# Adjacency layer on one core: x in two transfers, the blocks of out in one, shorter loops

### What is the reference?

```python
# x [8192, 64], adj [8192, 8192] (mostly zeros, stored dense), float32
h = jnp.maximum(_layernorm(x, axis=-1), 0.0)
Ax = adj @ h
outer = 0.01 * jnp.sum(h * Ax, axis=1, keepdims=True)
return x + (1.0 - 0.1 * h - outer)
```

### What was edited?

Quarter 0 of x is still a transfer of its own, and quarters 1 to 3 become one. Row tile 4 alone is loaded in halves, the first half on a semaphore of its own (`early_loaded`), which ScalarE waits for ahead of the weights of row tile 4; row tiles 5 to 7 are loaded whole, when their slot has been used in full. VectorE's first four row tiles go into its loop. TensorE's loop has a body of two row tiles (before: four). Of the last eight row tiles, number 62 lands in three parts instead of halves, number 63 in four as before. The seven blocks of out go in one transfer when row tile 55 is finished, the first six rows per partition of the last block in one when row tile 61 is; GpSimd waits at the end for the stores. Constants of the semaphore waits follow.

```diff
@@ -52,7 +52,8 @@
 
     PIECES = [piece_columns(u)[1] for u in range(NP)]
     HALVES = [sum(PIECES[:3]), sum(PIECES[3:])]
-    TAIL = [HALVES] * (2 * SLOTS - 1) + [[sum(PIECES[:2]), sum(PIECES[2:4]), PIECES[4], PIECES[5]]]
+    THIRDS = [sum(PIECES[:2]), sum(PIECES[2:4]), sum(PIECES[4:])]
+    TAIL = [HALVES] * (2 * SLOTS - 2) + [THIRDS, THIRDS[:2] + PIECES[4:]]
     TAIL_LOADS = [[(sum(widths[:i]), w) for i, w in enumerate(widths)] for widths in TAIL]
     NW = NT - len(TAIL)
 
@@ -94,7 +95,9 @@
             b = BANKS - TB + n % TB
             return gram[:, b * BANK:(b + 1) * BANK]
 
-        x_loaded = [sem(f"x_loaded{q}") for q in range(NQ)]
+
+        x_loaded = [sem("x_loaded_first"), sem("x_loaded_rest")]
+        early_loaded = sem("early_loaded")
         adj_loaded = [sem(f"adj_loaded{s}") for s in range(SLOTS)]
 
         piece_loaded = [[sem(f"piece_loaded{k}_{j}") for j in range(max(len(TAIL[k]), len(TAIL[k + SLOTS])))]
@@ -125,25 +128,23 @@
 
         @block.sync
         def _(sp):
-            def load(b, r, first=0, end=N):
-                sp.dma_start(adj_rows[:, r % SLOTS, first:end],
-                             adj_v[b, r, :, first:end]).then_inc(adj_loaded[r % SLOTS], 16)
+            def load(b, r):
+                sp.dma_start(adj_rows[:, r % SLOTS, :], adj_v[b, r, :, :]).then_inc(adj_loaded[r % SLOTS], 16)
 
             def slot_used(b, r, pieces):
 
                 sp.wait_ge(gram_used, (b * RB + (r // SLOTS - 1)) * RP + (r % SLOTS * NP + pieces))
 
-            for q in range(NQ):
-                sp.dma_start(base[:, q * QB:(q + 1) * QB, :], x_v[:, q * QB:(q + 1) * QB, :]).then_inc(x_loaded[q], 16)
+            sp.dma_start(base[:, 0:QB, :], x_v[:, 0:QB, :]).then_inc(x_loaded[0], 16)
+            sp.dma_start(base[:, QB:NB, :], x_v[:, QB:NB, :]).then_inc(x_loaded[1], 16)
             for r in range(SLOTS):
                 load(0, r)
-            for r in range(SLOTS, 2 * SLOTS):
-
-                slot_used(0, r, NP // 2)
-                load(0, r, 0, HC)
-                slot_used(0, r, NP)
-                load(0, r, HC, N)
-            for r in range(2 * SLOTS, R):
+
+            slot_used(0, SLOTS, NP // 2)
+            sp.dma_start(adj_rows[:, 0, 0:HC], adj_v[0, SLOTS, :, 0:HC]).then_inc(early_loaded, 16)
+            slot_used(0, SLOTS, NP)
+            sp.dma_start(adj_rows[:, 0, HC:N], adj_v[0, SLOTS, :, HC:N]).then_inc(adj_loaded[0], 16)
+            for r in range(SLOTS + 1, R):
                 slot_used(0, r, NP)
                 load(0, r)
             with sp.Fori(1, NB - 1) as b:
@@ -161,13 +162,10 @@
                                      adj_v[NB - 1, r, :, c:c + w]).then_inc(piece_loaded[r % SLOTS][j], 16)
 
 
-            for b in range(NB - 1):
-                sp.wait_ge(out_ready, (b + 1) * R)
-                sp.dma_start(out_v[:, b, :], base[:, b, :]).then_inc(stored, 16)
-            for first, end in ((0, R - 4), (R - 4, R - 2)):
-                sp.wait_ge(out_ready, NT - R + end)
-                sp.dma_start(out_v[:, NB - 1, first * D:end * D],
-                             base[:, NB - 1, first * D:end * D]).then_inc(stored, 16)
+            sp.wait_ge(out_ready, NT - R)
+            sp.dma_start(out_v[:, 0:NB - 1, :], base[:, 0:NB - 1, :]).then_inc(stored, 16)
+            sp.wait_ge(out_ready, NT - 2)
+            sp.dma_start(out_v[:, NB - 1, 0:(R - 2) * D], base[:, NB - 1, 0:(R - 2) * D]).then_inc(stored, 16)
 
         @block.gpsimd
         def _(pool):
@@ -184,6 +182,7 @@
                 pool.wait_ge(decay_ready, q + 1)
                 b_q = base[:, q * QB:(q + 1) * QB, :].rearrange("p b (r d) -> p (b r) d", r=R)
                 nc.gpsimd.tensor_tensor(b_q, b_q, h[:, q, :, :], ALU.add).then_inc(base_ready, 1)
+            pool.wait_ge(stored, 16 * 4)
 
         @block.vector
         def _(dve):
@@ -200,7 +199,8 @@
 
             def centre(q):
                 x_q = base[:, q * QB:(q + 1) * QB, :].rearrange("p b (r d) -> p (b r) d", r=R)
-                dve.wait_ge(x_loaded[q], 16)
+                if q < len(x_loaded):
+                    dve.wait_ge(x_loaded[q], 16)
                 chain(nc.vector.reduce_sum(total[:, q, :], x_q, AX.X))
                 nc.vector.scalar_tensor_tensor(out=h[:, q, :, :], in0=over_features(total[:, q, :]), scalar=1.0 / D,
                                                in1=x_q, op0=ALU.mult, op1=ALU.subtract).then_inc(centred, 1)
@@ -255,13 +255,10 @@
                     c, w = piece_columns(u)
                     sum_columns(k, c, w, partial[:, i * SLOTS + k, u:u + 1]).then_inc(gram_used, 1)
 
-            for k in range(SLOTS):
-                dve.wait_ge(adj_loaded[k], 16)
-                sum_row_tile(0, k)
-            with dve.Fori(1, NI - 2) as i:
+
+            with dve.Fori(0, NI - 2) as i:
                 for k in range(SLOTS):
-
-                    dve.wait_ge(adj_loaded[k], i * 16 + 32)
+                    dve.wait_ge(adj_loaded[k], i * 16 + 16)
                     sum_row_tile(i, k)
 
             def piece_landed(k, c):
@@ -326,7 +323,7 @@
 
             def buffer_free(i, m):
 
-                pe.wait_ge(gram_used, i * RP + (m - 2))
+                pe.wait_ge(gram_used, i * (2 * NP) + (m - 2))
 
             def second_half(i, k):
                 for u in range(NP // 2, NP):
@@ -334,19 +331,20 @@
                     gram_piece(k, u)
 
             def first_half(i, k):
-                pe.wait_ge(weights_ready, i * SLOTS + (k + 1))
+                pe.wait_ge(weights_ready, i * 2 + (k + 1))
                 for u in range(NP // 2):
                     buffer_free(i, k * NP + u)
                     gram_piece(k, u)
 
-            with pe.Fori(0, NI - 1) as i:
-                for k in range(SLOTS):
-                    second_half(i, k)
-                    first_half(i, k + 1)
-            for k in range(SLOTS):
-                second_half(NI - 1, k)
-                if k + 1 < SLOTS:
-                    first_half(NI - 1, k + 1)
+
+            with pe.Fori(0, NT // 2 - 1) as i:
+                second_half(i, 0)
+                first_half(i, 1)
+                second_half(i, 1)
+                first_half(i, 2)
+            second_half(NT // 2 - 1, 0)
+            first_half(NT // 2 - 1, 1)
+            second_half(NT // 2 - 1, 1)
 
         @block.scalar
         def _(act):
@@ -418,6 +416,9 @@
                 if r == 1:
                     act.wait_ge(base_ready, 1)
                 else:
+                    if r == SLOTS:
+
+                        act.wait_ge(early_loaded, 16)
                     next_weights(0, r)
                 if r >= 2:
                     finish(0, r - 2)
@@ -444,7 +445,6 @@
             nc.scalar.activation(y, y, ACT.Identity, bias=partial[:, NT - 1, NP - 2:NP - 1]).then_inc(out_ready, 1)
             act.wait_ge(last_ready, 1)
             store(NB - 1, R - 1, R)
-            act.wait_ge(stored, 16 * (NB + 3))
 
 
 # ---- launch: one core; inputs and outputs as the reference has them ----
```

### What did one profiled run look like?

How to read it: one execution, slowest core, us unless ns; L and a number is a source line. 1 busy time by engine, 2 the same in 40 slices (tenths; PEclk the granted TensorE clock), 3 DMA queues, 4 the chain that set the end, 5 groups by cost and what they waited for, 6 DMA issues and landing times.

```text
span 639.7 us, 7265 instructions
## 1 busy us (share of the span) xinstructions
PE 552.2 (86%) x2112; PEld 374.8 (59%) x2112; DVE 609.0 (95%) x818; ACT 141.8 (22%) x411; POOL 14.5 (2%) x14
## 2 busy tenths in 40 slices
PE   0699999999999988888889889889889888899995
PEld 0566666666666655555556556556556555566663
DVE  7999999999999999999999999999999999999998
ACT  3442212222122212212112122122122122122211
POOL 0071000000000000000000000000000000000000
PEclk9999999999999999999999999999999999999999
DMA  8999999999999999999999999999999999999998
GB/s 350 428 430 431 426 441 428 426 434 432 441 428 428 428 432 434 438 428 428 428 432 438 434 430 426 428 436 434 434 430 426 428 438 432 421 428 430 428 424 328
DMA packets 13911, 272.71 MB, mean 426 GB/s; under 512 B 1744, under 2 KB 2000, under 8 KB 4176
## 3 DMA queue, kind: packets, MB, share of 16 engines
q1 hardware_dynamic: 13616, 272.57, 99.5%
q10 hardware_dynamic: 288, 0.07, 0.0%
HBM read 270.53 MB, written 2.10 MB: 426 GB/s over the span
## 4 chain that ended last, share of the span: by engine, by line
PE 70%; DVE 14%; issue 8%; DMA 6%; DVEq 1%; ACT 0%; SPq 0%
PE gram L295 70%; DVE adj_rows L249 10%; DMA adj_rows<-adj 5%; DVEq L249 1%; DVE h L223 1%; DVE squares L210 1%; DVE total L204 1%; DVE hilo L233 1%; DMA base<-x 1%; DVE hilo L232 0%; DVE h L205 0%; ACT hT L369 0%; DVEq L254 0%; PE gram L307 0%; DVE rstd L218 0%
## 5 line engine op out<-in xcount | busy, mean ns | idle before, releaser
L249 DVE SCALAR_TENSOR_TENSOR adj_rows<-adj_rows,gram 128x1536 f32<-128x1536 f32 (+1 forms) x384 | 578.2, 1572 | 23.3 <-PE gram L295 21.9
L295 PE MATMUL gram<-hT,weights 128*128 128x512 f32 x2048 | 541.1, 406 | 60.2 <-DVE adj_rows L249 57.3
L295 PEld LDWEIGHTS gram<-hT,weights 128*128 128x128 f32 x2048 | 365.3, 188 | 235.0 <-DVE adj_rows L249 164.1
L373 ACT CAST weights<-hT 128x128 fp32r (+1 forms) x64 | 27.4, 428 | 346.5 <-PE gram L295 346.5
L403 ACT ACTIVATE unread<-partial 128x6 f32 (+1 forms) x63 | 13.1, 209 | 111.9 <-DVE adj_rows L249 111.9
L249 DVE DVE_READ_ACCUMULATOR adj_rows<-adj_rows,gram (+1 forms) x384 | 31.8, 83 | 0.0
L307 PE MATMUL gram<-ident,hilo 128*128 128x128 f32 x64 | 11.9, 351 | 22.0 <-DVE hilo L233 21.3
L374 ACT CAST weights<-hT 64x128 fp32r (+1 forms) x64 | 28.6, 447 | 0.7
L375 ACT CAST weights<-hT 64x128 fp32r (+1 forms) x64 | 28.5, 446 | 0.7
L307 PEld LDWEIGHTS gram<-ident,hilo 128*128 128x128 f32 x64 | 9.6, 181 | 24.1 <-issue 17.7
L407 ACT ACTIVATE base<-base,outer (+1 forms) x63 | 22.0, 349 | 7.2
(11 more groups left out here) (19 smaller groups left out, 8.1 us busy)
## 6 DMA issues: line engine op xcount, KB each, us to landing
adj_rows<-adj SPq DMA_DIRECT2D x52, 4096.0 KB, 29.4
adj_rows<-adj SPq DMA_DIRECT2D x22, 2048.0 KB, 24.9
base<-x SPq DMA_DIRECT2D x4, 512.0 KB, 5.9
out<-base SPq DMA_DIRECT2D x7, 256.0 KB, 21.7
adj_rows<-adj SPq DMA_DIRECT2D x1, 1536.0 KB, 26.9
adj_rows<-adj SPq DMA_DIRECT2D x1, 1280.0 KB, 29.7
adj_rows<-adj SPq DMA_DIRECT2D x1, 768.0 KB, 31.0
adj_rows<-adj SPq DMA_DIRECT2D x1, 512.0 KB, 31.9
```

What stands on the lines that cost most here:

```text
L249: return nc.vector.scalar_tensor_tensor(out=a, in0=a, scalar=-R_CONST, in1=products, op0=ALU.mult, op1=ALU.mult, accum_out=accum)
L295: ins = nc.tensor.matmul(out_j, weights[:, k % 2, s, :], hT[:, c + j:c + j + BANK], start=(s == 0), stop=(s == 1))
L373: nc.scalar.copy(weights[:, r % 2, 0, :], rows[:, b, r, :])
```

### What were the times without the change?

| what | value |
|---|---|
| median of 3 runs | 641.41 us (641.26 to 642.32) |
| profiled execution, its own time | 641.59 us |
| its span in the trace | 639.7 us |
| granted TensorE clock, mean | 0.998 |
| VectorE busy | 609.0 us (95%) |
| TensorE busy | 552.2 us (86%) |
| ScalarE busy | 141.8 us (22%) |
| SyncE's DMA queue, share of 16 engines' span | 99.5% |
| bytes moved | 272.71 MB, mean 426 GB/s |

### Faster or slower?

Run time stayed within half a per cent, up by 0.17%.

The kernel after takes 642.35 us (median of 22 runs, 641.72 to 644.18), against 641.28 us for the kernel before in runs beside it (22 runs, 640.93 to 643.29): ratio 1.0017, 95% interval 1.0011 to 1.0024, so 1.07 us or 0.17% slower. The profiled execution took 643.64 us, 1.3 us above the median, so its trace shows more loss than the median has.

The account below looks back on a forecast made before the run. The prediction took the loads, at about 430 GB/s, to bound the kernel. A dry queue of 1.8 us less 0.8 us saved at the end made it 1.0 us longer: 642.4 us, between 640.5 and 643.7.

Parts of the forecast that it names:

- The loads bound the kernel, so an early stall moves the end: Whole kernel: a row tile takes about 9.7 us to load, VectorE 8.98 us; a stall near the start moves the end equally.
- VectorE starts 2 to 3.7 us later: Start: with quarters 1 to 3 of x in one transfer, VectorE waits for all, so its chain shifts by 2 to 3.7 us.
- The middle that was used, 3.3 us: Start: the shift of VectorE's chain taken from the 2 to 3.7 us range, moving row tile 5's request to about 57.2 us.
- The queue dry for 1.8 us: Row tile 5: asked for whole at about 57.2 us, queue worked off at about 56.7, some 1.3 us from issue to flow.
- Thirds of row tile 62 save 0.8 us: End: VectorE's waits of 0.3 to 0.4 us for each half of row tile 62 go, about 0.8 us less.
- The shorter loops change no work: nothing from them: Loops of the changed kernel: shorter loops change no work, so they contribute nothing to the time.
- the forecast of 1.0 us: Whole kernel: 1.8 us for the dry queue less 0.8 us at the end, 1.0 us longer, giving 642.4 us.

### Why was the prediction right, and where its sum was not?

The main cause of the outcome, 1.07 us slower, is shown: x in two transfers together with whole loads of row tiles 5 to 7 lets the load queue run dry at about 57 us. The load rate from 56 to 62 us fell from 419 to 314 GB/s. With x in four transfers again and all else changed the kernel took 640.50 us, 1.85 less than the changed one, at 437 GB/s there; with row tiles 4 to 7 in halves again and x still in two it took 641.05 us, 1.30 less, at 423 GB/s. The two parts alone in the kernel before took 642.75 us, 1.42 more. With either part undone the kernel is faster than the kernel before (641.33 us beside these runs), so the loss needs both; what either part costs by itself was not measured.

- The loads bound the kernel, so an early stall moves the end: right. VectorE was busy without a break through the dip, and waited for loads only from row tile 22 on, at 236.97 us: the stall at 57 us is paid for when VectorE's backlog is used up.
- VectorE starts 2 to 3.7 us later, since it waits for all of quarters 1 to 3: right, 2.8 us (first product at 38.31 us, 35.53 before). The middle that was used, 3.3 us, put the last quarter's landing before the change at about 10 us, where the rows give 2.3 + 8.2 = 10.5; after it the one transfer landed sooner, at 1.3 + 8.1 = 9.4 us. Row tile 5 was asked for at 56.88 us; 57.2 was forecast.
- The queue dry for 1.8 us: right in size. The runs give 1.3 to 1.85 us, depending on which part is undone, and 1.42 us for the two parts alone; in the profiled execution row tile 5 landed 1.67 us later behind row tile 4 than the usual 9.71 us.
- Thirds of row tile 62 save 0.8 us: the waits of VectorE went, as forecast, but the term was mis-sized. Halves put back cost nothing in the changed kernel (642.32 us) and 0.37 us with x in four (640.87 against 640.50), neither clear of noise. What VectorE gains at the end is given back in part by the last store: from issue to landing it took 1.9 to 2.0 us with thirds, 1.5 to 1.7 with halves. What delays that store was not tried. Counted from the last landing of row tile 29, the profiled executions take 338.8 to 339.1 us more with thirds and 338.7 to 339.3 with halves: no gain shows there.
- "The shorter loops change no work: nothing from them": this step failed. With the loops of before put into the kernel with x in four, the time rose from 640.50 to 641.57 us, by 1.07 us. The trace then has a second code load at 110 us, one packet of 16 KB that takes 1099 ns of one DMA engine. The row tile in flight landed 0.6 us later than in a kernel with short loops, and the later ones with it. That this load makes up all of the 1.07 us is argued, not shown, and it need not cost the same each time: in the trace of the kernel before a second load of 1099 ns, at 111 us, left the last landings where they were (row tiles 9 and 10 landed 9.73 us apart, 9.71 is usual), as it would on an engine that was not the latest.

So the forecast of 1.0 us was met by a sum with wrong parts, and its closeness to 1.07 is in part luck: the loss is of about the size forecast, but what these runs show to pay it back comes from the shorter loops, and little or nothing from the thirds. Nor do the parts as measured add up: 1.42 us for the dry queue less 1.07 for the loops and 0.37 for the thirds is about nothing, not 1.07; and with x in four the kernel is 0.83 us below the kernel before, not 1.07 + 0.37 = 1.44. The rest, 0.6 to 1.1 us, stays open; it is of the size of the noise of several such differences, and the single store and the whole loads with x in four were not undone alone. The forecast counted the work that the loops issue, which does not change, and left out the code that they load, which the trace shows to delay the landings of the loads that are the bound.

The Trainium skill, in "Runtime: NRT & Kernel Launch", section "Instruction fetch mechanics", says that engines fetch code in blocks of 16 KiB over a DMA queue of their own, at a cost that is mostly hidden. The block's size agrees with the packet here, beside which the trace has packets of 8 KB. At the load at 110 us VectorE shows no wait, as if the cost were hidden; but the loads are the bound, and their landings stayed 0.6 us later from there on, in a kernel that took 1.07 us more.

### What carries over to other kernels?

When the loads bound a kernel, a stretch in which the queue is empty is lost at the end, also one near the start with VectorE busy (here 1.3 to 1.85 us): compare the time at which each buffer is asked for again with the time at which the queue will have worked off what it holds. Merging transfers delays the first use to the last byte, and whole instead of half reloads delay the request; here undoing either one won the loss back. Shorter loops were worth 1.07 us here though they issue the same work; a code load in between the data loads is the part of it that a trace shows, 0.6 us.

### What did the runs show that was not expected?

A transfer has landed when the last of its sixteen engines is done, and in these traces one engine, or a few, lag behind the rest by an amount that then stays almost the same for hundreds of microseconds, while the queue is full. The sixteen completion signals of row tile 29, read from the traces (us; shifted so that the last landing is 0.1 us ahead of VectorE's start on it; the lag is the last less the mean):

```
kernel                       mean of 16   last     lag
before                       300.96       302.77   1.81
after                        302.49       304.87   2.38
after, row tile 62 in halves 302.35       302.97   0.62
after, x in four             300.24       301.54   1.30
```

The mean is 1.4 to 1.5 us later with the dry queue than in the kernel before, in both kernels of the table that have it. The lag differs from trace to trace, and the time goes with the last landing: in all eight profiled executions, one of each kernel, the time is 338.7 to 339.3 us more than the last landing of row tile 29, as the trace has it without the shift. The execution of the kernel after with 2.38 us of lag took 643.64 us and that with row tile 62 in halves, with 0.62 us, took 642.16. That the lag makes up the 1.3 us by which the former exceeds its median fits this, but the other executions were not traced. In the kernel after with halves at row tile 62, the dry queue let the late engine catch up: its lag went from 1.26 us at row tile 4 to 0.61 at row tile 5. In the kernel before with the two parts alone it went from 1.90 to 0.43 us there, and at the second code load it rose again, from 0.80 to 2.07. In the profiled execution of the kernel after it rose instead when the queue ran dry, from 1.54 to 2.74 us. So an empty queue costs the time of all engines and can pay back the lag of one or add to it, and one trace of such a kernel is not enough to price a microsecond.

The Trainium skill, in "DMA: Bandwidth & Descriptors", section "Why a DMA increments its semaphore by 16 and not by 1", says that a transfer runs on up to sixteen engines which finish independently. The lags of 0.6 to 2.4 us here agree; that they last while the queue is full is what these traces add.
